# Second attention of a Perceiver layer: scores made transposed in 64x32 tiles, VectorE's 32x32 block transposes, rotation on GpSimd

**Profiler page.** One profiled execution on the slowest core, in us unless ns is written; L12 is line 12 of the kernel. 1 busy time (PEld: TensorE's weight loads), 2 busy tenths in 40 slices (PEclk: granted clock), 3 DMA queues, 4 the chain that ended last, 5 costly groups with the idle time before them and its releaser, 6 DMA issues. The chain is left out here.

```text
span 443.1 us, 13629 instructions
## 1 busy us (share of the span) xinstructions
PE 400.0 (90%) x3964; PEld 327.2 (74%) x3964; DVE 323.0 (73%) x947; ACT 316.8 (72%) x900; POOL 203.9 (46%) x422
## 2 busy tenths in 40 slices
PE   2889999999999999999997899988798999999930
PEld 2467777777777777777765678878788999999930
DVE  5668878878888888888785588888875556655636
ACT  4578888889888889888887687653204777777524
POOL 0835566566565665565633100130003777775530
PEclk9999999999999999999999999999858999999985
DMA  6244233232233111111000000000200121111026
GB/s 181 73 114 124 83 89 100 89 90 62 73 96 94 36 41 42 36 47 36 24 3 0 1 0 1 2 1 1 96 1 18 55 55 50 56 54 45 32 76 239
DMA packets 21328, 25.66 MB, mean 58 GB/s; under 512 B 4592, under 2 KB 17840, under 8 KB 21168
## 3 DMA queue, kind: packets, MB, share of 16 engines
q1 hardware_dynamic: 18816, 21.04, 16.1%
q0 software_dynamic: 2048, 4.20, 3.1%
q10 hardware_dynamic: 432, 0.02, 0.1%
HBM read 21.05 MB, written 4.19 MB: 57 GB/s over the span
## 5 line engine op out<-in xcount | busy, mean ns | idle before, releaser
L411 ACT ACTIVATE PR<-PS,nmax 128x257 f32<-128x257 f32 x256 | 118.0, 474 | 25.6 <-DVE nmax L606 25.5
L606 DVE TENSOR_REDUCE nmax<-PS 128x1 f32<-128x257 f32 x256 | 91.0, 417 | 33.5 <-PE PS L907 33.5
L914 PE MATMUL PS<-I,PR 128*128 128x128 f32 x512 | 66.4, 273 | 0.0
L1123 PE MATMUL PS<-XGT,GU 128*128 (+1 forms) x468 | 58.7, 275 | 0.1
L914 PEld LDWEIGHTS PS<-I,PR 128*128 128x128 f32 x512 | 58.0, 141 | 0.3 <-issue 0.3
L1123 PEld LDWEIGHTS PS<-XGT,GU 128*128 128x128 f32 x468 | 55.4, 192 | 0.4 <-issue 0.4
L359 POOL DMA_INDIRECT XG<-x_table,IDX x32 | 30.7, 958 | 50.6 <-DVE IDX L806 41.1
L411 ACT ACTIVATION_READ_ACCUMULATOR PR<-PS,nmax 128x1 f32 x256 | 52.0, 203 | 0.0
L301 POOL TENSOR_TENSOR O<-OM 128x64 f32<-128x64 f32 x64 | 20.4, 319 | 67.1 <-DVE OM L626 67.1
L907 PE MATMUL PS<-KV,QM 32*128 32x257 f32 x512 | 45.8, 427 | 1.9 <-ACT PR L411 1.2
L296 POOL TENSOR_TENSOR CR<-CR,CL 128x256 f32<-128x256 f32 x64 | 39.1, 613 | 10.0 <-DMA CR<-ctxT 10.0
(11 more groups left out here) (190 smaller groups left out, 747.8 us busy)
## 6 DMA issues: line engine op xcount, KB each, us to landing
CR<-ctxT SPq DMA_DIRECT2D x64, 128.0 KB, 2.1
WE<-w_experts SPq DMA_DIRECT2D x8, 576.0 KB, 3.8
Y<-y_table SPq DMA_DIRECT2D x4, 512.0 KB, 5.3
NAMES<-lanes SPq DMA_DIRECT2D x1, 1288.0 KB, 6.2
X<-x SPq DMA_DIRECT2D x4, 256.0 KB, 4.3
x_table<-xe SPq DMA_DIRECT2D x4, 256.0 KB, 2.4
out<-X SPq DMA_DIRECT2D x4, 256.0 KB, 2.3
XG<-x_table,IDX POOLq DMA_INDIRECT x32, 2.6
```

Of the source, the lines that this page charges most:

```text
L411: a.activation(PR[:, j % 2, gr, 0:S], src, ACT.Exp, bias=bias, accum_out=rsum[:, j % 2, gr:gr + 1]).then_inc(exped, 1)
L606: v.tensor_reduce(nmax[:, gr:gr + 1], bank[gr][:, 0:S], AX.X, ALU.max, negate=True).then_inc(max_ready, 1)
L914: ins = t.transpose(bank[4 + ch][:, 128 * gr:128 * gr + 128], PR[:, j % 2, gr, KC * ch:KC * ch + KC], I128[:, :])
L1123: ins = t.matmul(bank[bk][:, 128 * n:128 * n + 128], GU[:, s % WRING, half + 128 * n:half + 128 * n + 128], XGT[:, bass.ds(tile_of(s, own) ...
```

**Starting point.**

- time, median of 3 runs: 445.64 us (445.17 to 445.73)
- profiled execution: span from the first to the last instruction (its own total time is not listed apart): 443.1 us
- PE busy: 400.0 us, 90% of the span
- DVE busy: 323.0 us, 73%
- ACT busy: 316.8 us, 72%
- POOL busy: 203.9 us, 46%
- mean granted TensorE clock: 0.964 of full speed
- first turning of rows for the second attention to the choice of experts: about 239 to 320 us

**Reference program.**

```
c_kv    = x @ W_dkv                                  # 32 wide, shared by 8 heads
query_c = (x @ W_dq) @ W_uq;  query_r = rotate(softplus((x @ W_dq) @ W_qr))
key_c   = c_kv @ W_uk;        key_r   = rotate(softplus(x @ W_kr))
scores  = (query_c . key_c + query_r . key_r) * scale     # per head
out     = softmax(scores) @ (c_kv @ W_uv) @ W_out
x       = x + out
```

**Modification.** The scores come out transposed (keys on partitions) with the keys as weights, in tiles of 64 rows and 32 columns, one for each tile of rows, sequence and half: 16 matmuls of 128 columns for a pair where there were 8 of 64. VectorE turns them in 32x32 blocks from PSUM into a new SBUF tile, which the maximum and the subtraction then read. VectorE turns the probabilities too, in place of TensorE's transposes and ScalarE's copy. The four rotation operations of all pairs but the first go from VectorE to GpSimd. The joined weights are laid out by head, PSUM banks are dealt out anew, both turns of the queries stand together, the loops run one pair further ahead at the start, and the weighing of a pair is done within its own turn of the loop.

```diff
             def latent_scores(n):
                 t.wait_ge(b["xt_second"], n + 1)
                 t.wait_ge(b["keys"], n + 1)
                 if n >= 1:
-                    t.wait_ge(b["pt_out"], n)
+                    t.wait_ge(b["s"], n)
+                if n >= 2:
+                    t.wait_ge(b["x2"], n - 1)
                 for s in range(2):
                     for j in range(4):
-                        dst = bank[5][:, 256 * s:256 * s + 256].rearrange("p (r m) -> p r m", r=2)[:, :, 32 * j:32 * j + 32]
-                        ins = t.matmul(dst, XT[:, s, j, :, :].rearrange("p n q -> p (n q)"),
-                                       KB[:, s, j, :, :].rearrange("p r k -> p (r k)"), start=True, stop=True)
-                ins.then_inc(b["s"], 1)
-            def turn_probs(n):
-                t.wait_ge(b["se"], n + 1)
-                for s in range(2):
-                    for r in range(2):
-                        ins = t.transpose(bank[5][:, 256 * s + 128 * r:256 * s + 128 * r + 128], SE[:, s, r, :], I128[:, :])
-                ins.then_inc(b["pt"], 1)
+                        for r in range(2):
+                            rows = slice(64 * r, 64 * r + 64)
+                            ins = t.matmul(bank[4 + r][32 * j:32 * j + 32, 128 * s:128 * s + 128], KB[rows, s, 32 * j:32 * j + 32],
+                                           XT[rows, s, j, :, :].rearrange("p n q -> p (n q)"), start=True, stop=True)
+                ins.then_inc(b["st"], 1)
...
+            def turn_scores(n):
+                v.wait_ge(b["st"], n + 1)
+                if n >= 1:
+                    v.wait_ge(b["sub"], n)
+                v.transpose(ST_[:, :, :].rearrange("p m k -> p (m k)").rearrange("p (s r n) -> p s r n", s=2, r=2), turned_scores).then_inc(b["s"], 1)
+            def turn_probs(n):
+                v.wait_ge(b["se"], n + 1)
+                if n >= 1:
+                    v.wait_ge(b["pv"], n)
+                v.transpose(PTb[:, :, :, :].rearrange("p s r q -> p (s r q)"), SE[:, :, :, :].rearrange("p s r m -> p (s r m)")).then_inc(b["pt"], 1)
...
+            def rotated(n):
+                g.wait_ge(b["sp"], n + 1)
+                g.wait_ge(b["rot"], 2 * n)
...
+                g.tensor_tensor(MC[:, :, :, :].rearrange("p g a d -> p (g a) d"), halves, bc(cosT[:, :].unsqueeze(1), full), ALU.mult).then_inc(b["mc"], 1)
+                g.tensor_tensor(MS[:, :, :, :].rearrange("p g a d -> p (g a) d"), halves, bc(sinT[:, :].unsqueeze(1), full), ALU.mult).then_inc(b["ms"], 1)
...
+                g.tensor_tensor(TT[:, n % 2, :, 1, 0:16], MC[:, :, 0, :], MS[:, :, 1, :], ALU.subtract).then_inc(b["rot"], 1)
+                g.tensor_tensor(TT[:, n % 2, :, 1, 16:32], MS[:, :, 0, :], MC[:, :, 1, :], ALU.add).then_inc(b["rot"], 1)
             for n in range(PAIRS):
+                if n >= 1:
+                    rotated(n)
                 blocks(n)
...
# order of the calls, VectorE, turn n (-2 to 8)
+            normalise(n - 1); softplus(n + 2); norm_sums if n == 7; turn_scores(n); centred_scores(n)
+            turn_sums(n - 1); turn_probs(n); residual2(n - 1); normalise_x2(0, 12) if n == 7
# order of the calls, TensorE, turn n (-3 to 8)
-            turn_probs(n - 1); queries_and_keys(n + 2); weigh_compressed(n - 1); latent_scores(n)
-            turn_queries(n + 1, 0); turn_keys(n + 1); latent_out(n - 1); turn_queries(n + 1, 1); turn_normed(n + 3)
+            latent_scores(n); turn_queries(n + 1, 0); turn_keys(n + 1); turn_queries(n + 1, 1)
+            queries_and_keys(n + 3); turn_normed(n + 4); latent_out(n - 1); weigh_compressed(n)
# order of the calls, ScalarE, turn n (-4 to 8)
+            turned_queries(n + 1, 0); turned_keys(n + 1); turned_queries(n + 1, 1); normed(n + 4); softmax_exp(n)
+            softplus_exp(n + 3); softplus_log(n + 3); normed_turned(n + 4); latent_copy(n + 3)
```

More of the change, by code:

```diff
@@ L60, in build @@
         WA = sb("WA", [CQ, NH, 2, 32])
-        WQK = sb("WQK", [128, 2, NH + 1, 32])
-        KB = sb("KB", [128, 2, 4, 2, 32])
+        WQK = sb("WQK", [128, NH + 1, 2, 32])
+        KB = sb("KB", [128, 2, 128])
         CKB = sb("CKB", [128, 3, 2, 132])
@@ L113, in build @@
         XT = sb("XT", [128, 2, 4, 4, 32], F32, second)
+        ST_ = sb("ST_", [128, 16, 32], F32, second)
         SD = sb("SD", [128, 16, 32], F32, second)
@@ L205, in build @@
         LATE = T - 4
-        qkv = PS[:, 1:4, 0:384].rearrange("p b (c n) -> p b c n", c=2)
-        by_bank = lambda ap: ap.rearrange("p (b g) d -> p b (g d)", b=3)
+        flat_banks = PS[:, :, :].rearrange("p b n -> p (b n)")
+        qkv = flat_banks[:, 512:512 + 18 * 64].rearrange("p (g c d) -> p g c d", c=2, d=32)
+        turned_rows_at = 3 * 512 + 128
         weighted = PS[:, 6:8, 0:264].rearrange("p s (r n) -> p s r n", r=2)
+        turned_key_rows = PS[0:64, 6:8, 264:392]
+        turned_scores = PS[:, 4:6, 0:256].rearrange("p r (s n) -> p s r n", s=2)
+        summed_rows = PS[:, 4:6, 256:384]
         AT_1, AT_2, AT_2B, AT_3, AT_3B = 0, 7, 14, 21, 28
@@ L251, in _ @@
             sp.dma_start(WA[:, :, 1, :], w_qr).then_inc(wqr_in, 16)
-            sp.dma_start(WQK[:, :, NH, :], w_kv.rearrange("p (c d) -> p c d", c=2)).then_inc(wqr_in, 16)
+            sp.dma_start(WQK[:, NH, :, :], w_kv.rearrange("p (c d) -> p c d", c=2)).then_inc(wqr_in, 16)
             sp.dma_start(WdqT[:, :], w_dqT).then_inc(wqr_in, 16)
@@ L320, in _ @@
                 shift_context(j, j, 0)
-            g.memset(KB[:, :, :, :, :], 0.0).then_inc(b["zeroed"], 1)
             g.wait_ge(in_wqk, 96)
@@ L351, in blocks @@
                                 bc(BM[:, :].unsqueeze(1).unsqueeze(3), shape), ALU.mult).then_inc(b["blocks"], 1)
+            def rotated(n):
+                g.wait_ge(b["sp"], n + 1)
+                g.wait_ge(b["rot"], 2 * n)
+                halves = SPL[:, :, :, :].rearrange("p g a d -> p (g a) d")
+                full = [128, 36, 16]
+                g.tensor_tensor(MC[:, :, :, :].rearrange("p g a d -> p (g a) d"), halves, bc(cosT[:, :].unsqueeze(1), full), ALU.mult).then_inc(b["mc"], 1)
+                g.tensor_tensor(MS[:, :, :, :].rearrange("p g a d -> p (g a) d"), halves, bc(sinT[:, :].unsqueeze(1), full), ALU.mult).then_inc(b["ms"], 1)
+                g.wait_ge(b["mc"], n + 1)
+                g.wait_ge(b["ms"], n + 1)
+                if n >= 2:
+                    g.wait_ge(b["T_second"], n - 1)
+                g.tensor_tensor(TT[:, n % 2, :, 1, 0:16], MC[:, :, 0, :], MS[:, :, 1, :], ALU.subtract).then_inc(b["rot"], 1)
+                g.tensor_tensor(TT[:, n % 2, :, 1, 16:32], MS[:, :, 0, :], MC[:, :, 1, :], ALU.add).then_inc(b["rot"], 1)
             for n in range(PAIRS):
+                if n >= 1:
+                    rotated(n)
                 blocks(n)
@@ L435, in _ @@
                     a.wait_ge(absorbed, 3)
-                    a.activation(WQK[:, :, 0:NH, :].rearrange("p c h d -> p h c d"),
-                                 bank[6][:, :].rearrange("p (h c d) -> p h c d", h=NH, c=2), ACT.Copy).then_inc(absorbed_out, 1)
+                    a.activation(WQK[:, 0:NH, :, :].rearrange("p h c d -> p (h c d)"), bank[6][:, :], ACT.Copy).then_inc(absorbed_out, 1)
                     root_inverse(a, AT_2, 1, 0, EARLY)
@@ L451, in normed_turned @@
                     a.wait_ge(b["qkv"], n)
-                a.activation(xlT[:, :, :].rearrange("p s n -> p (s n)"), bank[0][:, 0:256], ACT.Copy).then_inc(b["xlT"], 1)
+                a.activation(xlT[:, :, :].rearrange("p s n -> p (s n)"), flat_banks[:, turned_rows_at:turned_rows_at + 256], ACT.Copy).then_inc(b["xlT"], 1)
             def softplus_exp(n):
                 a.wait_ge(b["qkv"], n + 1)
-                a.activation(by_bank(EX[:, :, :]), qkv[:, :, 1, :], ACT.Exp).then_inc(b["exp"], 1)
+                a.wait_ge(b["turned"], min(n + 2, PAIRS))
+                a.activation(EX[:, :, :], qkv[:, :, 1, :], ACT.Exp).then_inc(b["exp"], 1)
             def softplus_log(n):
@@ L469, in turned_queries @@
                 if n >= 1:
-                    a.wait_ge(b["s"], n)
-                a.activation(XT[:, s, :, :, :].rearrange("p j n q -> p n j q"), bank[4][:, :].rearrange("p (n j q) -> p n j q", n=4, j=4),
+                    a.wait_ge(b["st"], n)
+                a.activation(XT[:, s, :, :, :].rearrange("p j n q -> p n j q"), bank[0][:, :].rearrange("p (n j q) -> p n j q", n=4, j=4),
                              ACT.Copy).then_inc(b["xt_second" if s else "xt_first"], 1)
@@ L474, in turned_keys @@
                 a.wait_ge(b["T_keys"], n + 1)
+                if n >= 1:
+                    a.wait_ge(b["st"], n)
                 for r in range(2):
-                    own = KB[64 * r:64 * r + 64, :, :, r, :].rearrange("p s j k -> p (s j) k")
-                    ins = a.activation(own, bank[0][0:64, 256:512].rearrange("p (m k) -> p m k", k=32), ACT.Copy)
+                    ins = a.activation(KB[64 * r:64 * r + 64, :, :], turned_key_rows, ACT.Copy)
```

(135 more changed lines are left out.)

12 lines of the change are left out of this document (2 added, 10 removed).

**Predicted.** TensorE was taken as the limit of a steady pair (7.75 of 8.10 us busy). About 5 us from five full pairs, perhaps 1 from the last two, about 2 lost at the end: about -4, so 441.5 us (438 to 446, 8 in 10).

**Outcome.** New time over old: 1.0044, so close to no change.

The changed kernel takes 448.29 us (median of 20 runs, 443.23 to 451.43) where the kernel before takes 445.62 us in the same comparison (20 runs): a ratio of 1.0044, with a 95% interval of 1.0023 to 1.0065. It is slower by about 2 us. The ratio is taken over fast runs and leaves out three runs of the changed kernel, of 450.42 to 451.43 us, so it gives less than the 2.7 us between the two medians. The profiled execution took 448.15 us, with a span of 446.3 us; VectorE's busy time fell from 323.0 to 316.9 us, TensorE's from 400.0 to 396.1, GpSimd's rose from 203.9 to 236.9. Over the other 17 runs of the changed kernel the time goes with the mean granted TensorE clock: 0.962 in the run of 443.23 us, 0.951 in that of 449.74 (correlation -0.76).

What follows compares the result with a forecast made beforehand.

Steps and rivals of the forecast that it cites:

- 5 us gained in five steady pairs: Loop: a steady pair falls from 8.10 to 7.0 to 7.2 us, 5 us over five full pairs.
- 1 us in the two last ones: Last two pairs of the loop: they give back perhaps 1 us.
- 2 us lost at the end: Last pair's path: two block transposes before normalisation and routing, statistics behind a division; about 2 us lost.
- scores whose tiles do not overlap: TensorE's scores: tiles with shared rows do not overlap, pair 2 us longer than counted, kernel near 451 us; slower overall 0.13.
- a far slower GpSimd: Rotation on GpSimd: far slower on broadcast operands, which would do the same, kernel near 451 us; slower overall 0.13.
- waiting for ScalarE's copy: TensorE in a pair: both query turns share a bank, so the second waits about 0.5 us.
- The scores: TensorE in a pair: 32 records of 128 columns take 1.3 us or less instead of 1.89, a gain of 0.6.
- GpSimd's rotation: GpSimd in a pair: products about 2.8 us, sums 1.4, so 4.2; at most 5 with blocks, fitting a pair ahead.

**Why the prediction was wrong.**

Forecast were 441.5 us and faster; measured 448.29, slower by 0.44%. The forecast was a sum: 5 us gained in five steady pairs, 1 us in the two last ones, 2 us lost at the end, about -4 us. It reckoned with TensorE at full granted clock, and it put the entry, the way to the first scores, at nothing without a reason. That is the step that failed: the entry grew by 4.8 us, most of it because the moved filler left TensorE idle and its clock fell. The two causes that it named for a slower kernel, scores whose tiles do not overlap and a far slower GpSimd, did not come. Three stages decide, each from the traces of before and after:

**The loop: right in kind, of about the size forecast.** TensorE was taken as the limit of a pair, with a pair of 7.0 to 7.2 us after; it is 6.60 us (6.28 busy and 0.32 of waiting for ScalarE's copy, where 6.5 and 0.5 were counted), and first to last scores shrank from 53.62 to 48.13 us, 5.5 us, where 6 were counted. That the totals lie so near is partly luck: a steady pair gained 1.5 us and not 1, while the sixth pair, whose clock fell, took 8.10 us against 6.67 before, and the second gained only 0.3 (7.81 against 8.10), held up by GpSimd. The scores were estimated at 1.3 us or less for a pair; the next work begins 0.60 us after their start:

```profile
272.85 0.67 PE L1048 MATMUL PS<-XT,KB 64*32 64x128 f32 x32
```

This line answers to the scores of the kernel before, 1.89 us for 16 records. The feared way to the other side, that tiles with shared rows do not overlap, did not come: 32 records of 128 columns in 0.60 us are 19 ns each. (By its own figures that way would have cost 2.5 us a pair, not 2: twice 1.89 less 1.3.) GpSimd's rotation was put at 4.2 us a pair, at most 5 with its blocks; the groups sum to 1.41 + 1.82 + 0.85 + 0.80 + 0.61 = 5.5 us, which still fits into 6.6. One product takes 1.41 us there and 0.757 on VectorE, 1.9 times as long. The Trainium skill, "GPSIMD Engine Reference", section 3.1, "Elementwise — side-by-side cycle accounting", has GpSimd 1.96 times slower for an addition of two tensors of 2,048 fp32 elements; the ratio of the product here comes near it. With the rotation put back on VectorE the first-to-last stretch was 64.86 us and VectorE was busy for 8.07 us of a pair of 8.87, so the loop's gain needs this move; how much of the 64.86 us is the place that the rotation had in VectorE's order was not separated.

**The entry: not counted, and the largest loss.** From the first products to the first scores the time rose from 13.32 to 18.12 us, 4.8 us. The new order of TensorE's calls put the filler matmuls behind the second pair's products and more behind the third's; TensorE idled 3.23 us, its granted clock fell to 0.50 (1.2 GHz), those products took 4.39 us instead of 2.18, and the filler stood in front of the first turning of queries: 3.7 of the 4.8 us lie behind the start of those products. The other 1.1 us are their later start, by the trace: the softplus now also waits for the next pair's turning, which shares its PSUM bank (0.8 us), and ScalarE copies the turned rows ahead of the latents. No run took that away. The place of the filler is shown as the cause from both sides: the old kernel with only its filler moved behind the products takes 450.13 us and has these products at 3.87 us; the changed kernel with the two idle stretches of the entry filled and no filler behind products has an entry of 14.26 us, with the 1.1 us still in it.

**The end: counted at 2 us, measured at 3.3.** The two block transposes (0.71 each) and the statistics behind the division (0.85) were counted. Not counted was the clock, which fell again when the pairs without query and key products left TensorE idle: the output products in front of the last-but-one sum took 2.09 us instead of 1.16. Filler in TensorE's waits of the last three turns brought the end from 17.08 to 16.16 us and the loop from 48.13 to 46.54; that kernel takes 444.90 us. The size hangs on the moment of the fall: in the run that filled only the first gap of the entry TensorE idled as long in the last pair, the clock fell about 1.1 us after the output products had begun, and the end took 16.21 us without any filler.

**The main cause, in one sum.** Entry, loop and end take 80.76 us before, 83.33 after, and 78.11 with those idle stretches of TensorE filled that had taken its clock, and no filler behind the products. So the idle stretches and the place of the filler are worth 5.2 us, twice the 2.6 us that the three stages lost, and with them mended the changed kernel takes 443.54 us against 445.94 for the kernel before, a ratio of 0.9935 (0.9897 to 0.9972). The change of algorithm is a gain, of 2.4 us where 4 were forecast, and the order of calls that came with it cost more. What remains of the loss at the end, 2.3 us against the kernel before, is by the trace VectorE's longer row of work, which the forecast had put at 2; no run took that away.

**What to carry to other kernels.**

Faster work on TensorE and a new order of its calls make idle time, and idle time can cost more than the work did. When a change reorders the calls around filler matmuls, follow TensorE's idle stretches through entry and end before counting the loop: filler belongs in the wait, ahead of what is waited for, never between a finished operand and its use. Filling one gap can hand the fall of the clock to the next gap, so look at the granted clock again after each.

**What the runs showed of the hardware.**

- The clock fell around idle stretches of 3.23, 2.17 and 1.90 us of TensorE, and most of the work behind them ran at 1.2 GHz: products of 4.39 and 3.87 us for 2.2, output products of 2.07 us for 1.16. Stretches of 0.83 and 0.92 us in the kernel before, and of 1.24 and 1.71 us in the changed kernel, left it at 2.4 GHz. With only the first gap of the entry filled, the same 1.90 us of idling was followed by output products of 1.16 us, and the fall came behind them.
- GpSimd and VectorE stop each other in one pairing. VectorE's subtraction of the maximum reads two SBUF tiles now. The timeline of the kernel after has its first meeting with GpSimd's second product, and a later one:

```profile
268.23 1.41 POOL L362 TENSOR_TENSOR MS<-SPL,sinT 128x576 f32<-128x576 f32 x1
268.24 1.95 DVE L723 TENSOR_TENSOR SD<-ST_,nm 128x512 f32<-128x512 f32 x1
...
275.99 0.69 DVE L723 TENSOR_TENSOR SD<-ST_,nm 128x512 f32<-128x512 f32 x1
276.04 1.90 POOL L362 TENSOR_TENSOR MS<-SPL,sinT 128x576 f32<-128x576 f32 x1
```

  Whichever began first kept its time (1.41, 0.69), and the other lost 1.26 or 0.5 us. The Trainium skill, "SBUF — State Buffer", section "SBUF: two separate sides", states this: a VectorE operation with two SBUF inputs and a GpSimd operation that reads SBUF exclude each other for a whole instruction. The rows agree, and in the run without rotation on GpSimd the subtraction took 0.692 us on average. By the trace this costs the changed kernel 1.2 us once, in the second pair, of 7.81 us among those of 6.60.
